# Reordering the query stage of a two-layer gated cross-attention kernel: weight blocks, latent split, scratch layout and one chunk load

## The edit

- The groups go in another order: blocks 0 and 1 for the first four batches, then both for the last four, then block 2, then block 3. The latents of batches 4 to 7 are turned after group 2 (`TURN_AFTER`).
- The turned latents rotate over four PSUM banks. ScalarE rounds them from PSUM straight to `xnT_hi`, VectorE subtracts from PSUM to make `xnT_lo`, and ScalarE then copies the float32 latents to `xnT`. VectorE's own cast is gone.
- GpSimd splits blocks 0 and 1 of Wq (before: 0 and 2), in pieces by k; VectorE splits blocks 2 and 3 (before: 1 and 3) at fixed groups.
- The DRAM scratch of the queries is laid out [HD, H, B, T] instead of [HD, B, H, T].
- SyncE issues the load of context chunk 1 before the stores of group 8 instead of group 12; VectorE rounds the chunks at groups 6 and 14 instead of 6 and 12.

```diff
@@ -246,7 +246,9 @@
 BLOCK_COLS = QP * 128
 
 QR = 4
-Q_GROUPS = [(kv, j, half) for kv in range(WB) for half in range(2) for j in range(QP)]
+Q_GROUPS = [(kv, j, half) for kvs in ((0, 1), (2,), (3,)) for half in range(2) for kv in kvs for j in range(QP)]
+TURN_AFTER, WQ_LO_AT, WQ_HI_AT, CHUNKS_AT, CHUNK1_LOAD = 2, {6: 2, 12: 3}, {3: 2, 6: 3}, {6: 0, 14: 1}, 8
+TURN_BANKS = (0, 1, 6, 7)
 NQ = len(Q_GROUPS)
 Q_MOVED = 64 * (NQ // QR)
 
@@ -327,14 +329,14 @@
                 sp.dma_start(io["latT"], xnT[:, :, :]).then_inc(lat_stored, 16)
                 for i in range(NQ):
                     (kv, j, half), slot = Q_GROUPS[i], i % QR
-                    if i == NQ // 2:
+                    if i == CHUNK1_LOAD:
                         load_chunk(sp, io, keep, 0, 1)
                     sp.wait_ge(q_lo_ready, i + 1)
                     batches = slice(half * (B // 2), (half + 1) * (B // 2))
                     for q, to in ((q_hi, io["q_hi"]), (q_lo, io["q_lo"])):
                         rows = q[:, slot, :].bitcast(F32).rearrange("d (b t) -> d b t", t=T)
-                        sp.dma_start(to[:, batches, kv * G + j, :], rows[0:HD]).then_inc(q_stored[slot], 16)
-                        sp.dma_start(to[32 * j:32 * (j + 1), batches, kv * G + G - 1, :], rows[HD:128]).then_inc(q_stored[slot], 16)
+                        sp.dma_start(to[:, kv * G + j, batches, :], rows[0:HD]).then_inc(q_stored[slot], 16)
+                        sp.dma_start(to[32 * j:32 * (j + 1), kv * G + G - 1, batches, :], rows[HD:128]).then_inc(q_stored[slot], 16)
                 sp.wait_ge(small_loaded, 16)
                 sp.wait_ge(lat_stored, 16)
                 for i in range(QR):
@@ -346,10 +348,11 @@
                 pool.wait_ge(ident_ready, 1)
                 nc.gpsimd.affine_select(out=keep["ident"][:, :], in_=keep["ident"][:, :], compare_op=ALU.not_equal,
                                         fill=1.0, base=0, pattern=[[-1, 128]], channel_multiplier=1).then_inc(ident_ready, 1)
-                for j in (0, 2):
+                for j in (0, 1):
                     pool.wait_ge(wq_hi_ready, j + 1)
                     for of, to in packed_pieces(j):
-                        last = nc.gpsimd.tensor_tensor(to(wq_lo), of(wq), to(wq_hi).bitcast(F32), ALU.subtract)
+                        for k in range(NK):
+                            last = nc.gpsimd.tensor_tensor(to(wq_lo)[:, k], of(wq)[:, k], to(wq_hi)[:, k].bitcast(F32), ALU.subtract)
                     last.then_inc(wq_lo_ready[0], 1)
                 pool.wait_ge(wkv_loaded, 32)
                 for i, name in enumerate(("wk", "wv")):
@@ -374,27 +377,42 @@
                         last = nc.scalar.activation(to(wq_hi), of(wq), ACT.Copy)
                     last.then_inc(wq_hi_ready, 1)
 
-                round_block(0)
-                for b in range(B):
-                    if b == B // 2:
-                        root(1)
-                        round_block(1)
-                        round_block(2)
-                    act.wait_ge(turned, b + 1)
-                    nc.scalar.activation(xnT[:, :, b * T:(b + 1) * T],
-                                         ps[:, b % 2, 0:NK * T].rearrange("p (k t) -> p k t", t=T),
-                                         ACT.Copy).then_inc(xnT_ready, 1)
-                round_block(3)
-
-                act.wait_ge(small_loaded, 16)
-                nc.scalar.activation(keep["tanh"][:, 0:4], keep["gates"][:, 0:4], ACT.Tanh).then_inc(gate_ready, 1)
-                nc.scalar.activation(keep["gates"][:, 5:6], keep["gates"][:, 4:5], ACT.Exp, scale=-1.0).then_inc(gate_ready, 1)
-                for i in range(NQ):
+                def turned_rows(b):
+                    return ps[:, TURN_BANKS[b % 4], 0:NK * T].rearrange("p (k t) -> p k t", t=T)
+
+                def round_latents(batches):
+                    for b in batches:
+                        act.wait_ge(turned, b + 1)
+                        nc.scalar.activation(xnT_hi[:, :, b * T:(b + 1) * T], turned_rows(b), ACT.Copy).then_inc(xnT_hi_ready, 1)
+
+                def keep_latents(batches):
+                    for b in batches:
+                        act.wait_ge(xnT_lo_ready, b + 1)
+                        nc.scalar.activation(xnT[:, :, b * T:(b + 1) * T], turned_rows(b), ACT.Copy).then_inc(xnT_ready, 1)
+
+                def round_queries(i):
                     act.wait_ge(q_done, i + 1)
                     if i >= QR:
                         act.wait_ge(q_stored[i % QR], 64 * (i // QR))
                     nc.scalar.activation(q_hi[:, i % QR, :], ps[:, 2 + i % 4, 0:HALF], ACT.Copy).then_inc(q_hi_ready, 1)
 
+                round_block(0)
+                round_latents(range(B // 2))
+                round_block(1)
+                keep_latents(range(B // 2))
+                root(1)
+                for i in range(NQ):
+                    round_queries(i)
+                    if i == TURN_AFTER:
+                        round_latents(range(B // 2, B))
+                        keep_latents(range(B // 2, B))
+                    if i in WQ_HI_AT:
+                        round_block(WQ_HI_AT[i])
+                    if i == NQ // 2:
+                        act.wait_ge(small_loaded, 16)
+                        nc.scalar.activation(keep["tanh"][:, 0:4], keep["gates"][:, 0:4], ACT.Tanh).then_inc(gate_ready, 1)
+                        nc.scalar.activation(keep["gates"][:, 5:6], keep["gates"][:, 4:5], ACT.Exp, scale=-1.0).then_inc(gate_ready, 1)
+
             @block.vector
             def _(dve):
                 done = [0]
@@ -408,13 +426,11 @@
                 def split_latents(batches):
                     for b in batches:
                         cols = slice(b * T, (b + 1) * T)
-                        dve.wait_ge(xnT_ready, b + 1)
-                        nc.vector.tensor_copy(xnT_hi[:, :, cols], xnT[:, :, cols]).then_inc(xnT_hi_ready, 1)
                         dve.wait_ge(xnT_hi_ready, b + 1)
-                        nc.vector.tensor_tensor(xnT_lo[:, :, cols], xnT[:, :, cols], xnT_hi[:, :, cols].bitcast(F32),
-                                                ALU.subtract).then_inc(xnT_lo_ready, 1)
-
-                for i in range(2):
+                        nc.vector.tensor_tensor(xnT_lo[:, :, cols], ps[:, TURN_BANKS[b % 4], 0:NK * T].rearrange("p (k t) -> p k t", t=T),
+                                                xnT_hi[:, :, cols].bitcast(F32), ALU.subtract).then_inc(xnT_lo_ready, 1)
+
+                def normalise_rows(i):
                     part = slice(i * (B // 2), (i + 1) * (B // 2))
                     dve.wait_ge(x_loaded[i], 16)
                     for b in range(part.start, part.stop):
@@ -430,19 +446,23 @@
                     for b in range(part.start, part.stop):
                         nc.vector.tensor_scalar(x_rows[:, b, :], x_rows[:, b, :], mv[:, b, 0:1], rstd[:, b:b + 1],
                                                 ALU.subtract, ALU.mult).then_inc(xn_ready, 1)
-                    split_latents(range(part.start, part.stop))
+
+                normalise_rows(0)
+                split_latents(range(B // 2))
+                normalise_rows(1)
                 for i in range(NQ):
-                    if i in (QP, 3 * QP):
-                        j = i // QP
-                        dve.wait_ge(wq_hi_ready, j + 1)
-                        for of, to in packed_pieces(j):
-                            last = nc.vector.tensor_tensor(to(wq_lo), of(wq), to(wq_hi).bitcast(F32), ALU.subtract)
-                        last.then_inc(wq_lo_ready[1], 1)
-                    if i in (NQ // 4, NQ // 2):
-                        round_chunk(nc, dve, keep, 0, 0 if i < NQ // 2 else 1)
                     dve.wait_ge(q_hi_ready, i + 1)
                     nc.vector.tensor_tensor(q_lo[:, i % QR, :], ps[:, 2 + i % 4, 0:HALF],
                                             q_hi[:, i % QR, :].bitcast(F32), ALU.subtract).then_inc(q_lo_ready, 1)
+                    if i == TURN_AFTER:
+                        split_latents(range(B // 2, B))
+                    if i in WQ_LO_AT:
+                        dve.wait_ge(wq_hi_ready, WQ_LO_AT[i] + 1)
+                        for of, to in packed_pieces(WQ_LO_AT[i]):
+                            last = nc.vector.tensor_tensor(to(wq_lo), of(wq), to(wq_hi).bitcast(F32), ALU.subtract)
+                        last.then_inc(wq_lo_ready[1], 1)
+                    if i in CHUNKS_AT:
+                        round_chunk(nc, dve, keep, 0, CHUNKS_AT[i])
                 dve.wait_ge(gate_ready, 2)
                 link(nc.vector.tensor_scalar(keep["gates"][:, 6:7], keep["gates"][:, 5:6], 1.0, None, ALU.add))
                 link(nc.vector.reciprocal(keep["sigmoid"][:, 0:1], keep["gates"][:, 6:7]))
@@ -453,10 +473,10 @@
                 def turn(batches):
                     for b in batches:
                         pe.wait_ge(xn_ready, b + 1)
-                        if b >= 2:
```

(17 more changed lines are left out.)

## What the kernel has to compute

```python
B, T, D = 8, 100, 512        # batches, latents, width; context: 1444 rows of 512
H, KV, HD = 16, 4, 96        # heads, key/value heads, head size
latents = layernorm(x)
q = (latents @ Wq.T).reshape(B, T, H, HD)
k, v = (concat([context, latents], axis=1) @ W.T for W in (Wk, Wv))   # KV heads each
out = softmax(q @ k.T / sqrt(HD)) @ v
x = x + tanh(g_xattn[0]) * (out @ Wo.T)
x = x + tanh(g_ffn[0]) * hyper_connections(layernorm(x))
x = x + tanh(g_xattn[1]) * cross_attention_1(layernorm(x), context)
x = x + tanh(g_ffn[1]) * swiglu(layernorm(x))
```

## The kernel as it stood

| | us |
|---|---|
| median of 3 runs | 1740.59 |
| the profiled execution, its own time | 1735.57 |
| its span | 1733.8 |
| PE busy | 1565.1 (90%) |
| DVE busy | 1194.1 (69%) |
| ACT busy | 873.6 (50%) |
| POOL busy | 484.9 (28%) |

### Profiler output for the unedited kernel

How to read it: one execution, slowest core, us unless ns; L and a number is a source line. 1 busy time by engine, 2 the same in 40 slices (tenths; PEclk the granted TensorE clock), 3 DMA queues, 4 the chain that set the end, 5 groups by cost and what they waited for, 6 DMA issues and landing times. The chain is left out here.

```text
span 1733.8 us, 26874 instructions
## 1 busy us (share of the span) xinstructions
PE 1565.1 (90%) x9112; PEld 1397.7 (81%) x9112; DVE 1194.1 (69%) x2756; ACT 873.6 (50%) x1785; POOL 484.9 (28%) x632
## 2 busy tenths in 40 slices
PE   4979999999999999999999999999749888589798
PEld 3979889889889989888988988977637688577597
DVE  7348668658758758887887887887369968426611
ACT  3223844754664673474474475367236534436532
POOL 3231102102102101101110211762057556256442
PEclk9989999999999999999999999999879988689999
DMA  6746022012011111012112212221564171123140
GB/s 208 172 110 166 21 61 57 17 53 69 17 48 51 35 52 51 23 42 56 40 25 56 57 31 52 76 87 36 197 169 138 55 238 46 44 93 114 55 133 29
DMA packets 120741, 133.35 MB, mean 77 GB/s; under 512 B 40562, under 2 KB 97010, under 8 KB 119298
## 3 DMA queue, kind: packets, MB, share of 16 engines
q1 hardware_dynamic: 120466, 131.68, 26.1%
q10 hardware_dynamic: 144, 0.00, 0.0%
HBM read 107.64 MB, written 26.00 MB: 77 GB/s over the span
## 5 line engine op out<-in xcount | busy, mean ns | idle before, releaser
L151 POOL TENSOR_TENSOR keep_c_lo<-keep_raw,keep_c_hi 128x256 fp32r<-128x256 f32 (+1 forms) x192 | 150.8, 815 | 812.5 <-ACT keep_c_hi L811 535.3
L1010 DVE TENSOR_TENSOR a_p_lo<-a_p,a_p_hi 128x400 fp32r<-128x400 f32 (+1 forms) x416 | 262.3, 637 | 113.4 <-ACT a_p_hi L826 110.2
L895 DVE TENSOR_REDUCE a_max<-a_ps 100x2 f32<-100x512 f32 (+1 forms) x448 | 259.3, 614 | 31.2 <-PE a_ps L1138 26.0
L821 ACT ACTIVATE a_p<-a_ps 128x400 f32<-128x400 f32 (+1 forms) x416 | 207.0, 498 | 69.3 <-PE a_ps L32 34.8
L826 ACT ACTIVATE a_p_hi<-a_p 128x400 fp32r<-128x400 f32 (+1 forms) x416 | 223.9, 538 | 27.0 <-PE a_ps L32 0.7
L775 ACT ACTIVATE a_k_hi<-a_ps 96x256 fp32r<-96x256 f32 (+3 forms) x288 | 109.4, 380 | 163.6 <-PE a_ps L32 160.1
L1138 PE MATMUL a_ps<-a_k_hi,a_q_hi 96*100 96x256 f32 (+1 forms) x768 | 167.7, 288 | 9.9 <-DVE a_max L895 6.8
L30 PE MATMUL a_ps<-keep_c_hi,keep_wkv 128*128 128x256 f32 (+1 forms) x576 | 167.6, 291 | 8.9 <-PEq L309 8.8
L1418 POOL TENSOR_TENSOR t_c_lo<-t_feats,t_c_hi 128x256 fp32r<-128x256 f32 (+1 forms) x184 | 122.9, 708 | 182.8 <-ACT t_c_hi L1411 86.2
L886 DVE TENSOR_TENSOR a_k_lo<-a_ps,a_k_hi 96x256 fp32r<-96x256 f32 (+3 forms) x288 | 121.5, 422 | 71.5 <-ACT a_k_hi L775 65.5
L775 ACT ACTIVATE a_v_hi<-a_ps 128x384 fp32r<-128x384 f32 (+1 forms) x104 | 51.0, 491 | 227.5 <-PE a_ps L32 227.5
(11 more groups left out here) (295 smaller groups left out, 3662.4 us busy)
## 6 DMA issues: line engine op xcount, KB each, us to landing
keep_raw<-in_ctxT SPq DMA_DIRECT2D x40, 512.0 KB, 4.1
t_feats<-in_ctxT SPq DMA_DIRECT2D x16, 1024.0 KB, 5.5
t_feats<-in_ctxT SPq DMA_DIRECT2D x8, 840.0 KB, 6.6
t_feats<-in_wgT SPq DMA_DIRECT2D x20, 256.0 KB, 3.6
t_feats<-in_wuT SPq DMA_DIRECT2D x20, 256.0 KB, 3.9
t_feats<-in_wdT SPq DMA_DIRECT2D x20, 256.0 KB, 4.5
a_scale<-recip_scratch SPq DMA_DIRECT2D x32, 150.0 KB, 2.7
q_hi_scratch<-q_q_hi SPq DMA_DIRECT2D x24, 150.0 KB, 2.5
```

The costliest lines, as they stand in the source:

```text
L151: last = nc.gpsimd.tensor_tensor(keep["c_lo"][:, slot, k, 0:n], keep["raw"][:, k, 0:n], keep["c_hi"][:, slot, k, 0:n].bitcast(F32), ALU.su ...
L821: nc.scalar.activation(p[0:n, g % 2, :], ps[0:n, S0 + g % 3, 0:G * T], ACT.Exp, scale=scale).then_inc(exp_done, 1)
L895: nc.vector.tensor_reduce(maxima[:, heads[0]:heads[-1] + 1, c], ps[0:T, S0 + n % 3, 0:len(heads) * CHUNKS[c][1]].rearrange("p (h k) -> p h ...
L1010: nc.vector.tensor_tensor(p_lo[0:n, s % RING, :], p[0:n, s % 2, :], p_hi[0:n, s % RING, :].bitcast(F32), ALU.subtract).then_inc(p_lo_ready, 1)
```

## On the chip

Run time went down by 0.86%.

| | before | changed |
|---|---|---|
| median, us (4 runs each) | 1738.64 | 1724.42 |
| ratio, with 95% interval | | 0.9914 (0.9900 to 0.9928) |
| the profiled execution, its own time / its span | 1735.57 / 1733.8 | 1726.54 / 1724.8 |
| first load of the next stage (end of the query stage) | 101.03 | 84.55 |

The change makes the kernel 14.2 us faster. Timed again later on one chip with two of the experiments, it took 1720.84 us (6 runs) against 1736.44 (23 runs), ratio 0.9912 (0.9892 to 0.9932). The profiled execution was the slowest of the four, so the two spans differ by 9.0 us only; stretches of the query stage are read from the traces, and the gain from the medians.

What follows compares the result with a forecast made beforehand. The prediction took SyncE's chain of stores to bound the query stage. Gains of 6 + 4.5 + 2 = 12.5 us, less 1 us for the first batch's loads, made 11.5 off 1740.6: 1729 us, range 1721.5 to 1735.

Steps and rivals of the forecast that it cites:

- The stores start sooner: Query stage, SyncE: first store near 34 instead of 39.95, without VectorE's casts and with latents 4 to 7 split later; about 6 us.
- The hole at the chunk's load closes: Query stage, SyncE's queue: the hole of about 5 us behind the second chunk's load nearly closes; about 4.5 us.
- Shorter issues from longer rows: Query stage, SyncE: longer contiguous rows shave a little off each store's issue; 2 us in the sum, at most some 3.
- TensorE does not bind: Query stage: TensorE runs 24 groups in about 57 us from about 21, ends near 78 and does not bind.
- The first batch pays 1 us for the query loads: Stage after the queries, first batch: query loads gathering 400-byte rows add 1 us to a wait of 1.8 us.
- Nothing in the other seven batches: Later seven batches: query loads are issued well ahead of use, so their 400-byte rows add nothing.
- The rival forecast: Scattered query loads cost 2 us in each of eight batches, first store stays at 39: 1752 us; slower by over 0.3%: 0.03.

## Looking back

### Why the prediction was right, and where its sizes were off

The forecast was 1729 us (1721.5 to 1735), 11.5 us faster; 1724.42 was measured, 14.2 us faster than 1738.64 beside it. The main cause is the one it named: the query stage ends when SyncE has issued its 96 stores of queries, and the change starts them sooner, closes a hole in them and makes each shorter. The stage's end, which is the next stage's first query load, moved from 101.0 to 84.6 us. That the number of issues binds is shown by sending the same bytes in 48 transfers: the stage ended 3.4 us sooner still, at 81.2. The kernel then took 1716.8 us, ratio to before 0.9877 against 0.9914, or 6 us less; the 3 us beyond the stage's end came in the first batch behind it. The Trainium skill (DMA: Bandwidth & Descriptors, Issuing engines are not separate DMA queues) calls the sequencer's time to initiate a DMA "usually small relative to the DMA itself". One store here agrees, with 0.42 to 0.45 us of issue against a median of 2.0 us to landing; 96 of them in one queue do not stay small.

Point by point:

- **The stores start sooner: forecast 6 us, measured 7.5** (39.95 to 32.49; 31.33 in a second trace). The forecast gave two reasons, VectorE's casts gone and the latents of batches 4 to 7 split after three groups. With the casts back in the new order the first store came at 34.3 and the stage ended 2.3 us later. With the latents also put ahead of the first groups it came at 38.0. So the source of the split is worth 1.8 us at the first store, or 3.0 against the second trace, and the order of the evictions 3.7. The 2.0 us that are left up to 39.95 lie in parts that these two kernels kept as changed. The traces point to GpSimd's blocks: in the kernel before, GpSimd was at work until 37.2, in those two until 33.9, and one 128x400 subtraction of VectorE took 3.67 us beside it instead of 0.57; this was not tried by itself. As the forecast had it, the first store now stands behind the latents' own store (32.10), though q_lo of the first two groups was there by 27.9; putting that store later was not tried.
- **The hole at the chunk's load closes: forecast 4.5 us, measured 4.9.** The size was right, the reason only in part. The forecast had the queue standing behind the load. What stood was VectorE: ahead of the thirteenth group's q_lo it rounds the chunk, and it waited 9.8 us for that load to land, until 71.88; the stores went on at 73.09. With load and rounding alone put back, it waited 10.8 us, the stores paused for 4.6 us and the stage ended 5.5 us later.
- **Shorter issues from longer rows: forecast 2 us in the sum, "at most some 3", measured 3.5.** The forecast sized this term from no row, and it came out beyond its stated bound. With the old layout alone the stage ended 5.6 us later. The tail from the last issue to the next stage shrank too, by 0.6 us, which the forecast left out.
- **TensorE does not bind: forecast end near 78, measured 76.2**, with SyncE's last issue at 82.3. Putting the old order of the blocks back cost TensorE 1.75 us and the stage 0.8 us, no more than two traces of one kernel differ; the kernel took 1724.6 us. The order of the blocks, the first thing the change does, is not shown to be a part of the gain.
- **The first batch pays 1 us for the query loads: measured 1.7 us more of waiting**, 3.5 instead of 1.8. Of the 16.5 us at the stage's end some 2 do not arrive in the time. From the first query load to that of the second batch the traces have 114.8 us before and 117.0 after. That this is the price of the layout is not shown: it was 116.1 with the old layout alone put back, 117.4 with the old layout, the old chunk load and the old split together, and 114.0 with the new layout and half the transfers. TensorE's granted clock differs as well: in the first three stretches of 5 us of that batch it was 0.67, 0.67 and 0.99 before, 0.56, 0.78 and 0.88 after, and 0.53, 1.00 and 1.00 with half the transfers.
- **Nothing in the other seven batches**: from the second batch's first query load to the eighth's it was 830.3 us before (215.84 to 1046.17) and 829.2 after (201.51 to 1030.67). The rival forecast, 2 us lost in each batch to scattered query loads, is out.

The sum of the forecast terms, 12.5, was 4 us short of the 16.5 measured at the stage's end, and the charge for the first batch about 1 us short; the two misses partly cancel, and 2 us of the distance between 1729 and 1724.42 are only the kernel before, timed at 1740.59 and then at 1738.64. That three parts make the gain is shown by undoing them together: with layout and chunk undone the stage ended at 94.2 and the kernel took 1729.8 us (ratio 0.9969, 0.9956 to 0.9981); with the latents split from SBUF and ahead of the first groups as well, 100.0 and 1737.7 us (1.0006, 0.9993 to 1.0019), beside 1720.8 for the changed kernel.

What stays open: with the layout, the chunk or the latents' place and source put back alone, the stage ended 4.6 to 5.6 us later, yet the medians were 1723.9, 1725.5 and 1723.8 us, none more than 1.1 us above the changed kernel's, and the ratios 0.9920, 0.9926 and 0.9909. The traces show the loss on its way: 4.0 to 4.8 us at the second batch's first query load, 1.9 to 3.9 at the eighth's. Behind that one the same code took between 687.1 and 694.1 us from trace to trace, 694.1 and 689.6 in two of the changed kernel. A loss of 4 us would give a ratio of 0.9937, which lies inside the intervals of all three (0.9902 to 0.9939, 0.9907 to 0.9945, 0.9880 to 0.9937), if at their upper ends. How much of the first 5 us reaches the end of the kernel is so not settled; more runs of one single part would settle it.

### What to carry to other kernels

When a stage writes its results in many small transfers from one queue, count the issues: 96 at about half a microsecond ended 6 us after the matmuls that they served, and merging them in pairs brought another 3.4 us at the stage's end, while putting back the old order of the matmuls cost 0.8. Look at what an in-order engine does ahead of the first item that feeds such a queue, and at any wait for a load placed ahead of one, since both delay all of it. A part whose delay is within the scatter of a few runs is followed in the trace, from one landmark to the next, and confirmed by undoing several parts together.

### What the runs showed of the hardware

- The issue time on SyncE depends on the transfer's shape, if weakly: 0.45 and 0.52 us with rows of 400 bytes, 0.42 and 0.44 with rows of 1,600, and 0.58 to 0.61 for twice the bytes in such rows. Most issues of a kind took these times; of the 96, two to seven in every trace took 0.8 to 2.1 us.
- Right behind the 1,600 KB store of the latents the first three issues of stores took 1.36, 1.25 and 1.22 us; in a second trace of the same kernel the second to fifth took 0.90 to 1.26. Where the stores began 6 us or more behind it, as before (39.95) and with three parts undone (37.95), only one of the first eight was long (1.88 and 2.12 us). The third query load, a gather of 400-byte rows, took 2.85 us to issue, 1.2 in four other kernels that gather such rows, and 0.41 in the kernel before. An issue seems to grow when much is still queued ahead of it; no run tried this by itself.
- A VectorE cast from SBUF to SBUF beside a GpSimd subtraction took 3.41 us instead of 0.36 and ended 0.2 us after it. The Trainium skill (SBUF — State Buffer, SBUF: two separate sides) calls the port pair that the two engines share "an exclusive lock, not a bandwidth split"; this row agrees. The subtractions that read one operand from PSUM took 2.00 us for four beside GpSimd's cast (28.72 to 30.19) and the same GpSimd subtraction; four of the same shape took 2.01 us while GpSimd stood still:

```profile
29.43 2.00 DVE L430 TENSOR_TENSOR q_xnT_lo<-q_ps,q_xnT_hi 128x400 fp32r<-128x400 f32 x4
```

```profile
30.27 3.52 POOL L361 TENSOR_TENSOR keep_wkv<-q_wkv,keep_wkv 128x1536 fp32r<-128x1536 f32 x1
```
